# Powers on GpSimd in place of reciprocals on VectorE and square roots on ScalarE

## The edit

In attention the reciprocal and the multiply of each block leave VectorE. GpSimd raises the denominators to the power -1 and multiplies, one block late: the division of a block stands in GpSimd's queue behind the masks of the next block. The denominators get a second buffer, and VectorE's copy of a block waits until the division of two blocks earlier is done. In the layer norms GpSimd raises variance plus epsilon (128 x 4 values) to the power -0.5, where ScalarE took the root and VectorE the reciprocal.

```diff
@@ prep, gpsimd
+                pool.memset(g.powers[:, 0:1], -0.5).then_inc(pads_ready, 1)
+                pool.memset(g.powers[:, 1:2], -1.0).then_inc(pads_ready, 1)
@@ attention
-        den = s_("den", [P, QW])
+        den = [s_(f"den{i}", [P, QW]) for i in range(2)]
...
+                def divide(u, i):
+
+                    wait_apart(pool, passed, den_ready, at(u, NQT, i + 1))
+                    pool.tensor_tensor(den[i % 2][:], den[i % 2][:], g.powers[:, 1:2].to_broadcast([P, QW]), ALU.pow).then_inc(rden_ready, 1)
+                    wait_apart(pool, passed, o_out[i % 2], at(u, 128, 64 * (i // 2) + 64))
+                    wait_apart(pool, passed, rden_ready, at(u, NQT, i + 1))
+                    pool.tensor_tensor(o_norm[i % 2][:], o_sb[i % 2][:], den[i % 2][:], ALU.mult).then_inc(o_ready, 1)
+
                 def body(u, first, last, second):
...
                                     put_v(u + 1, qt + 1)
+                                if qt < NQT - 1:
+                                    divide(u, NQT - 2 - qt)
+                                elif not first:
+                                    divide(u - 1, NQT - 1)
...
                 body(NU - 1, False, True, False)
+                divide(NU - 1, NQT - 1)
                 first.gpsimd(pool)
@@ attention, vector
+                dve.nop().then_inc(o_ready, 2)
...
                         dve.wait_ge(probs_used, at(u, NGR, LAST[qt] + 1 + NPB))
+                        dve.wait_ge(o_ready, at(u, NQT, i + 1))
                         nc.vector.tensor_copy(o_sb[i % 2][:], p_o[i % 2][:]).then_inc(o_copied, 1)
                         wait_apart(dve, passed, o_copied, at(u, NQT, i + 1 + 2))
 
-                        nc.vector.stream_shuffle(den[:], o_sb[i % 2][:], [HD] * STRIP).then_inc(den_ready, 1)
-                        dve.wait_ge(den_ready, at(u, NQT, i + 1))
-                        nc.vector.reciprocal(den[:], den[:]).then_inc(rden_ready, 1)
-                        dve.wait_ge(rden_ready, at(u, NQT, i + 1))
-                        dve.wait_ge(o_out[i % 2], at(u, 128, 64 * (i // 2) + 64))
-                        nc.vector.tensor_tensor(o_norm[i % 2][:], o_sb[i % 2][:], den[:], ALU.mult).then_inc(o_ready, 1)
+                        nc.vector.stream_shuffle(den[i % 2][:], o_sb[i % 2][:], [HD] * STRIP).then_inc(den_ready, 1)
@@ layer norms
+def ln_rstd(pool, g, n, ready):
+
+    pool.tensor_tensor(g.rs[:, n], g.mv[:, n, :, 1], g.powers[:, 0:1].to_broadcast([P, TG]), ALU.pow).then_inc(ready, 1)
+
+
 def ln_apply(nc, g, step, n, tile, out):
 
-    step(nc.vector.reciprocal(g.rs[:, n], g.sd[:, n]))
     for j in range(TG):
...
@@ mix_first and ffn: ScalarE's roots go, GpSimd calls ln_rstd
-        for n in range(2):
-            act.wait_ge(var_ready, n + 1)
-            nc.scalar.activation(g.sd[:, n], g.mv[:, n, :, 1], ACT.Sqrt).then_inc(std_ready, 1)
...
+            @block.gpsimd
+            def _(pool):
+                def body(it, first, last):
+                    if not first:
+                        wait_apart(pool, passed, var_f, it)
+                        ln_rstd(pool, g, 2, rstd_f)
+                    if not last:
+                        for k in range(2):
+                            wait_apart(pool, passed, var_m, at(it, 2, k + 1))
+                            ln_rstd(pool, g, k, rstd_m)
```

More of the change, by code:

```diff
@@ L204, in build @@
         g.ones = arena("ones", [P, 1])
+        g.powers = arena("powers", [P, 2])
         g.worst = arena("worst", [P, 1])
@@ L903, in body @@
                             sp.dma_start(staged[:], wffn[W_ONE + u]).then_inc(w_two_in, 16)
-                        wait_apart(sp, passed, o_ready, at(u, NQT, i + 1))
+                        wait_apart(sp, passed, o_ready, at(u, NQT, i + 3))
                         for h in range(QH):
@@ L1165, in ln_apply @@
                                          ALU.subtract, ALU.mult))
-MIX_STEPS = 2 * TG + 1 + TG + 1 + 2 * TG + 1 + TG
-MIX_X2 = 2 * TG + 1 + TG + 1
+MIX_STEPS = 2 * TG + TG + 1 + 2 * TG + TG
+MIX_X2 = 2 * TG + TG + 1
 def mix_first(nc, g, ctx, x, wo, w1s, w2s, h1s, h2s, w3s, attn_t, banks, p_flag):
@@ L1191, in mix_first @@
     var_ready = sem("var_m")
-    std_ready = sem("std_m")
+    rstd_ready = sem("rstd_m")
     xt_ready = sem("xt_m")
@@ L1213, in gpsimd @@
         pool.memset(ones[:], 1.0).then_inc(ones_ready, 1)
+        for n in range(2):
+            pool.wait_ge(var_ready, n + 1)
+            ln_rstd(pool, g, n, rstd_ready)
     def scalar(act):
@@ L1234, in vector @@
         ln_stats(nc, g, step, 0, y, var_ready)
-        dve.wait_ge(std_ready, 1)
+        dve.wait_ge(rstd_ready, 1)
         ln_apply(nc, g, step, 0, y, x2)
@@ L1243, in vector @@
         nc.vector.tensor_scalar(g.w_exact[0:1, :], p_flag[0:1, 0:1], 0.0, None, ALU.is_le)
-        dve.wait_ge(std_ready, 2)
+        dve.wait_ge(rstd_ready, 2)
         ln_apply(nc, g, step, 1, x2, lambda j: g.xf[:, j])
@@ L1297, in ffn @@
         var_f = sem("var_f")
-        std_f = sem("std_f")
+        rstd_f = sem("rstd_f")
         var_m = sem("var_mf")
-        std_m = sem("std_mf")
+        rstd_m = sem("rstd_mf")
         y_made = sem("y_made_f")
@@ L1304, in ffn @@
         out_done = sem("out_done")
-        LN_STEPS = 2 * TG + 1 + TG
+        LN_STEPS = 2 * TG + TG
         NPARTS = 2 * CHUNKS
@@ L1445, in _ @@
                 act.nop().then_inc(h23_ready, 2 * HC)
-                def tail(turn):
-                    act.wait_ge(var_f, turn + 1)
-                    nc.scalar.activation(g.sd[:, 2], g.mv[:, 2, :, 1], ACT.Sqrt).then_inc(std_f, 1)
                 def program(exact):
@@ L1458, in body @@
                                                  scale=S[:, 0, m:m + 1]).then_inc(gate_ready, 1)
[L1459 to L1464, removed]
                         for layer, whole_out in ((2, hb), (3, ha)):
@@ L1476, in program @@
                     peeled(act, NG, body)
-                    tail(NG - 1)
                 by_weights(act, program)
+            @block.gpsimd
[8 more added lines that the diff above has]
+                            ln_rstd(pool, g, k, rstd_m)
+                peeled(pool, NG, body)
+                pool.wait_ge(var_f, NG)
+                ln_rstd(pool, g, 2, rstd_f)
             @block.vector
@@ L1500, in tail_end @@
                 def tail_end(turn, step):
-                    dve.wait_ge(std_f, turn + 1)
+                    dve.wait_ge(rstd_f, turn + 1)
                     ln_apply(nc, g, step, 2, y_tile, y_tile)
@@ L1548, in body @@
                         if not last:
-                            dve.wait_ge(std_m, at(it, 2, 1))
+                            dve.wait_ge(rstd_m, at(it, 2, 1))
                             ln_apply(nc, g, step, 0, mix_y, lambda j: x2[:, slot, j])
@@ L1555, in body @@
                             ln_stats(nc, g, step, 1, lambda j: x2[:, slot, j], var_m)
-                            dve.wait_ge(std_m, at(it, 2, 2))
+                            dve.wait_ge(rstd_m, at(it, 2, 2))
                             ln_apply(nc, g, step, 1, lambda j: x2[:, slot, j], lambda j: g.xf[:, j])
```

## The computation

```python
def ln(x): return (x - mean(x)) / sqrt(var(x) + 1e-5)
def attn(x):
    q, k, v = heads(x @ Wq), heads(x @ Wk), heads(x @ Wv)
    q, k = rope(rmsnorm(q) * qw), rope(rmsnorm(k) * kw)
    return (softmax(causal(q @ k.T / 4)) @ v) @ Wo
def ffn(x):
    h = silu(x @ w1.T * s1) * (x @ w2.T * s2)          # 256 -> 1024
    h = gelu(h @ h1.T * t1); h = gelu(h @ h2.T * t2)   # 1024 -> 1024, exact gelu
    return h @ w3.T * s3                               # 1024 -> 256
x = x + ln(attn(ln(x)))
x = x + ln(ffn(ln(x)))
```

## The kernel as it stood

| what | value |
|---|---|
| time, median of 2 runs | 1402.99 us (1400.79 to 1405.19) |
| the profiled execution's own time | 1405.2 us |
| its span in the profile | 1403.5 us |
| TensorE matmul busy | 1327.0 us (95%) |
| ScalarE busy | 762.4 us (54%) |
| VectorE busy | 740.1 us (53%) |
| GpSimd busy | 201.9 us (14%) |
| 180 to 455 us (attention): TensorE, ScalarE, VectorE, GpSimd busy | 270.61, 271.40, 139.81, 69.74 of 275 us |
| 775 to 1035 us (feed-forward): the same | 260.00, 61.96, 148.58, 0.00 of 260 us |

### Its profile

How to read it: one execution, slowest core, us unless ns; L and a number is a source line. 1 busy time by engine, 2 the same in 40 slices (tenths; PEclk the granted TensorE clock), 3 DMA queues, 4 the chain that set the end, 5 groups by cost and what they waited for, 6 DMA issues and landing times. The chain is left out here.

```text
span 1403.5 us, 25175 instructions
## 1 busy us (share of the span) xinstructions
PE 1327.0 (95%) x7554; PEld 832.0 (59%) x7554; DVE 740.1 (53%) x1340; ACT 762.4 (54%) x1025; POOL 201.9 (14%) x394
## 2 busy tenths in 40 slices
PE   5997699999999999999599999999999999999996
PEld 2664233333333333333278888888888888888885
DVE  5986045446373534342674473745738456283633
ACT  3775699999999999999231221222213122231311
POOL 2665122223231313121000000000000000000000
PEclk9998699999999999999889999999999999999998
DMA  5467324333433233230210010100101001010000
GB/s 146 150 199 231 112 68 138 105 121 103 127 99 113 76 92 93 86 88 5 54 60 0 1 46 0 40 5 0 45 0 45 0 0 45 0 45 0 0 16 17
DMA packets 72220, 90.19 MB, mean 64 GB/s; under 512 B 17120, under 2 KB 49504, under 8 KB 70752
## 3 DMA queue, kind: packets, MB, share of 16 engines
q1 hardware_dynamic: 71088, 88.16, 21.0%
q10 hardware_dynamic: 1072, 1.31, 0.3%
HBM read 62.16 MB, written 27.26 MB: 64 GB/s over the span
## 5 line engine op out<-in xcount | busy, mean ns | idle before, releaser
L987 ACT ACTIVATE probs<-p_sc 128x1024 f32<-128x1024 f32 (+1 forms) x576 | 505.2, 1035 | 7.0 <-PE p_sc L1007 4.9
L1026 PE MATMUL p_o<-probs,V 128*32 128x512 f32 (+3 forms) x2560 | 325.7, 540 | 0.0
L1007 PEld LDWEIGHTS p_sc<-QT,KT 64*128 64x128 f32 x1280 | 114.5, 186 | 260.6 <-ACT probs L987 229.4
L1007 PE MATMUL p_sc<-QT,KT 64*128 64x512 f32 (+3 forms) x1280 | 231.1, 427 | 22.1 <-ACTq L981 15.0
L1474 ACT ACTIVATE temp<-bank,S_scales 128x512 f32<-128x512 f32 x128 | 86.5, 688 | 293.2 <-PE bank L1400 292.7
L1400 PE MATMUL bank<-ha_s,Wr 128*128 128x512 f32 x1024 | 240.6, 396 | 0.0
L1400 PE MATMUL bank<-hb_s,Wr 128*128 128x512 f32 x1024 | 240.0, 395 | 0.0
L1400 PEld LDWEIGHTS bank<-ha_s,Wr 128*128 128x128 f32 x1024 | 193.0, 188 | 44.7
L1400 PEld LDWEIGHTS bank<-hb_s,Wr 128*128 128x128 f32 x1024 | 192.3, 188 | 44.6
L1076 DVE COPY o_sb<-p_o 128x512 f32<-128x512 f32 x32 | 22.1, 689 | 291.2 <-PE p_o L1026 291.2
L946 POOL TENSOR_SCALAR_AFFINE_SELECT probs<-probs 128x256 f32<-128x256 f32 (+1 forms) x288 | 113.7, 414 | 398.8 <-ACT probs L987 396.9
(11 more groups left out here) (97 smaller groups left out, 906.7 us busy)
## 6 DMA issues: line engine op xcount, KB each, us to landing
QT<-qk_parts SPq DMA_DIRECT2D x256, 64.0 KB, 2.3
KT<-qk_parts SPq DMA_DIRECT2D x256, 64.0 KB, 2.3
staged<-wffn SPq DMA_DIRECT2D x11, 1024.0 KB, 4.9
qk_parts<-hi SPq DMA_DIRECT2D x32, 256.0 KB, 2.4
qk_parts<-lo SPq DMA_DIRECT2D x32, 256.0 KB, 2.9
X<-x SPq DMA_DIRECT2D x4, 1024.0 KB, 8.5
attn_t<-o_norm SPq DMA_DIRECT2D x128, 32.0 KB, 1.6
at_in<-attn_t SPq DMA_DIRECT2D x8, 512.0 KB, 3.6
```

Of the source, the lines that this page charges most:

```text
L987: nc.scalar.activation(probs[i % NPB][:, 0:n], p_s[i % NSB][:, 0:n], ACT.Exp).then_inc(probs_ready, 1)
L1007: ins = pe.matmul(p_s[i % NSB][:, n * QW + c:n * QW + c + w], KT[rows, h // 2, kb * P:(kb + 1) * P], QT[rows, h // 2, qt * QW + q0:qt * QW ...
L1026: ins = pe.matmul(p_o[order % 2][h * STRIP:(h + 1) * STRIP, q0:q0 + w], V[:, kb, h, :], probs[i % NPB][:, n * QW + c:n * QW + c + w], star ...
```

## Timing with the edit

The edit cost 161.9% of the run time.

| what | before | after |
|---|---|---|
| time, median | 1402.99 us | 3673.97 us (3672.79 to 3675.14, 2 runs) |
| ratio | | 2.6187 (95% interval 2.6139 to 2.6235) |
| the profiled execution's own time | 1405.2 us | 3675.14 us |
| its span | 1403.5 us | 3673.4 us |
| GpSimd busy | 201.9 us (14%) | 2871.4 us (78%) |

What follows compares the result with a forecast made beforehand. ScalarE's exponentials, TensorE close behind, were taken to pace attention, and TensorE the feed-forward stage. To 1403 us came 50 at seven boundaries and 6 at the last division, less 1 from norms: 1458 us, range 1397 to 1640.

Steps and rivals of the forecast that it cites:

- VectorE's reciprocals were free to keep: Attention: ScalarE's exponentials set the pace, TensorE close behind, so the 107.3 us of reciprocals VectorE loses shorten nothing.
- GpSimd is on the path through its masks: Attention: products with V wait for GpSimd's masks; a unit's third division queues ahead of the next unit's masks.
- about 4 us of work fit there for nothing: Unit boundaries in attention: about 4 us of GpSimd work fit before TensorE, then ScalarE, stalls.
- the power takes 10 us: Attention's division on GpSimd: one power estimated at 10 us, about twice a reciprocal of 5 to 6 us.
- the loss is what exceeds the room at seven unit boundaries: Attention: each of seven unit boundaries loses 10 + 1.1 - 4 = 7 us, 50 us in all.
- 6 us at the hand-over: Hand-over to the feed-forward stage: the last division, on GpSimd ahead of the first layer norm, adds about 6 us.
- not 55: Whole kernel: forecast loss of 55 us on top of 1403 us.
- 7 were reckoned: Each unit boundary in attention: 7 us lost, from power 10 plus multiply 1.1 less 4 free.
- the 1.1 us reckoned: GpSimd's multiply behind the power in attention's division: taken at 1.06 us, entered in the sum as 1.1 us.
- GpSimd becomes the limit of attention: Attention: at 20 us a power, divisions (84 us) and masks (14 us) exceed a unit's 65 to 68 us; kernel near 1650.
- the norms give back 1 us: Layer norms at the hand-over and very end: pow replacing root and reciprocal may give back about 1 us.
- The strongest case for the other side: Attention: power at multiply's rate, 1.1 to 1.3 us, nothing stalls, 1402 us; chance of within 2% was 0.29.

## Afterwards

### Why the prediction was wrong

The cause of the outcome is the price of one operation: the power -1 of 128x512 values takes GpSimd 81.9 us, and it stands in the queue between the masks that attention's products wait for. (Attention runs over eight units of four blocks each; every block ends with one such division.) With only the operation changed to a multiply on the same operands the instruction took 1.04 us and the kernel 1405.86 us, against 1402.96 us before and 3673.97 us with the power. With attention's division put back on VectorE and the powers kept in the norms it took 1407.77 us.

Point by point:

- That VectorE's reciprocals were free to keep: held. The prediction said that ScalarE and TensorE set attention's pace and that the 107 us which VectorE gives up shorten nothing. With a multiply in the power's place VectorE was busy 611 us in place of 740 us, and at 1405.86 us the kernel was not faster than before; against the kernel with the same norms and the division on VectorE it was 1.9 us faster, 0.14%, and where that comes from stays open.
- That GpSimd is on the path through its masks, and that the new division lands between those of one unit and the next: held. TensorE idled 2057 us for masks that took no longer than before.
- That about 4 us of work fit there for nothing: close. With the multiply in the power's place the division took 2.5 us and 0.9 us were left before the product that needs the first mask, so 3.4 us, at the one boundary looked at.
- That the power takes 10 us: this step failed, eightfold. It was scaled from VectorE's reciprocal, which takes five of VectorE's plain passes, doubled and put into GpSimd's passes. What one engine takes for a reciprocal did not carry over to another engine's power; the only number that could have carried the sum, GpSimd's own price of a power, was in no row. The range went up to 1640 us, as if that number were known to a factor of two.
- That the loss is what exceeds the room at seven unit boundaries, plus 6 us at the hand-over from attention to the feed-forward stage: the right mechanism for a small excess, but short even at 10 us. With the power taken of 64 columns only, 10.5 us each, the kernel took 1515.58 us, 112.6 us above the kernel before and not 55. TensorE's stalls at the seven boundaries were 61.3 us in all, 8.8 us each where 7 were reckoned for a power of 10 us. Left out were three things. The division ahead of a unit's last block has a gap of only eight groups of scores and stalled TensorE too, by 2.7 to 4.4 us where the multiply beside VectorE's rounding of weights took 2.3 to 3.2 us in place of the 1.1 us reckoned, and by 1.3 us elsewhere, 17.8 us in all. The seven units grew by another 14.5 us beyond TensorE's stalls, of which at least a part is its clock, 0.50 after a stall. And at the hand-over two divisions and not one stood ahead of the first norm: VectorE waited 17.2 us there, where 6 us were reckoned.
- That beyond some length GpSimd becomes the limit of attention: held. The prediction said so for 20 us, four divisions and the masks exceeding a unit's 65 to 68 us. At 81.9 us a block is 86.7 us on GpSimd, 32 blocks are 2774 us, and from the first power to the last multiply it was 2767 us.
- That the norms give back 1 us: wrong in sign. A power of 128x4 takes 1.0 us where root, reciprocal and the step between them took less: 1.29 us in place of 0.76 us from the start of the last statistics step to the scaling, at each of the three norms that nothing hides, 1.6 us in all. With the powers in the norms alone the kernel was 4.8 us slower; the other 3 us were not found in the trace.

The strongest case for the other side, a power at the price of a multiply, came within 4 us of the kernel with the multiply: 1402 us forecast, 1405.86 us measured. What it needed was the price. That the sum had the right direction was no luck, as the path was right; its size was a guess.

The Trainium skill, GPSIMD Engine Reference, section 4.1 Engine selection, gives elementwise add, multiply and max to VectorE, with GpSimd about twice as slow for two inputs. For the multiply the traces agree: 0.69 us on VectorE, 1.26 us on GpSimd, a factor of 1.8. The power, which is none of the three, took 81.9 us against 3.35 us for the reciprocal that it replaces, a factor of 24.

### What to carry to other kernels

When an operation moves to another engine, the sum needs that engine's price for that operation; here neither a plain pass of the engine nor a like function elsewhere bounded it, and if no row has it, the range must be as wide as the ignorance or the instruction be timed by itself first. Then ask what stands behind the long instruction in the same queue: here short masks, whose delay stopped TensorE and ScalarE although GpSimd had been idle 86% of the time. Few columns are cheap and many are not: 4 columns of powers cost 1 us, 512 cost 82 us, and fewer partitions do not help.

### What the runs showed of the hardware

GpSimd's power costs 0.159 us for each column, whatever the number of partitions: 1, 8, 16 and 128 partitions of 512 columns all took 82 us, 128 columns 20.7 us. The 32 powers of one execution, over different denominators, took 81.915 to 82.712 us, so these values made hardly a difference. The same instruction as a multiply took 1.04 us, about 2 ns a column. The Trainium skill, GPSIMD Engine Reference, section 2 Architecture, states that each of GpSimd's eight cores has 16 partitions of its own and works 16 lanes wide. The shapes agree: neither fewer cores nor fewer lanes in use shorten the instruction.

GpSimd and VectorE slow each other in some pairs. With a multiply in the power's place, VectorE's subtraction over 128x2048 took 3.01 us in place of 2.29 us while GpSimd's second multiply, which began about a microsecond into it, took 3.12 us in place of 1.26 us. With the power of 64 columns the multiply took 3.19 us beside the same subtraction, and the subtraction kept its 2.29 us. GpSimd and VectorE in the timeline of the kernel with the multiply:

```profile
386.89 3.01 DVE L1084 TENSOR_TENSOR staged<-staged,Wr 128x2048 f32<-128x2048 f32 x1
387.93 3.12 POOL L961 TENSOR_TENSOR o_norm<-o_sb,den 128x512 f32<-128x512 f32 x1 [0.18 <-POOL den L958]
```

The Trainium skill, GPSIMD Engine Reference, section 1 Specifications, names contention with VectorE's instructions that have two inputs in SBUF, and the subtraction is one; the trace agrees.

TensorE's clock fell with its work. In the stretch from 700 to 1200 us of the kernel after, TensorE was busy 109.59 of 500 us, in bursts between idle times of over 70 us, and the granted clock was 0.60 on average; in the feed-forward stage, where it was busy nearly throughout, it was 0.99. At the start of one burst, from 1141.9 to 1145 us, behind 79 us of idle time, it was 0.50 (1.2 GHz), and from 1145 to 1150 us 1.00 (2.4 GHz). The stretches in that order: their length and TensorE's busy time come first, the clock stands third from the end.

```profile
700.00:1200.00 500.00, 109.59 (x721) 37.49 (x721) 20.09 (x24) 98.33 (x109) 498.93 (x73) 0.60 0.07 19
3300.00:3673.00 373.00, 362.49 (x1729) 301.05 (x1728) 194.84 (x416) 79.01 (x108) 11.49 (x11) 0.99 0.05 16
1141.90:1145.00 3.10, 3.01 (x10) 0.87 (x10) 0.00 (x0) 0.00 (x0) 3.10 (x10) 0.50 0.19 42
1145.00:1150.00 5.00, 5.00 (x46) 1.80 (x44) 0.00 (x0) 4.66 (x5) 5.00 (x2) 1.00 0.47 134
```

With the powers at 82 us this cost little, since GpSimd's 86.68 us from one power to the next hold no wait for TensorE. With the power of 64 columns it cost time: after a stall of 7.86 us TensorE's first six products took 2.28 us in place of 1.06 us, and ScalarE, which waited for the scores behind them, stood 9.17 us.
